# POOL splits seven weight units after DVE's low parts of the stage instead of as soon as the slot is free

**Trace summary.** How to read it: one execution, slowest core, us unless ns; L and a number is a source line. 1 busy time by engine, 2 the same in 40 slices (tenths; PEclk the granted TensorE clock), 3 DMA queues, 4 the chain that set the end, 5 groups by cost and what they waited for, 6 DMA issues and landing times.

```text
span 1840.2 us, 23095 instructions
## 1 busy us (share of the span) xinstructions
PE 1604.1 (87%) x8839; PEld 1225.3 (67%) x8839; DVE 1001.3 (54%) x1749; ACT 420.1 (23%) x798; POOL 328.4 (18%) x198
## 2 busy tenths in 40 slices
PE   1798877786989799979987999977999998599998
PEld 0677767666757677867765788866767656365665
DVE  6777677777963762384264666773245314641222
ACT  2422111222311220120113332333225001311121
POOL 2101012052210111012010122120211100003554
PEclk9899999997989899989997999988999999789999
DMA  3213223441230010001020010110101230555332
GB/s 109 96 37 108 84 96 118 138 131 36 81 129 0 24 40 24 1 23 42 11 80 24 23 46 24 47 46 1 46 24 71 89 117 20 204 187 164 48 66 36
DMA packets 51266, 123.72 MB, mean 67 GB/s; under 512 B 8003, under 2 KB 28378, under 8 KB 44151
## 3 DMA queue, kind: packets, MB, share of 16 engines
q1 hardware_dynamic: 14735, 66.64, 10.2%
q10 hardware_dynamic: 26570, 45.35, 7.0%
q0 software_dynamic: 9856, 10.28, 3.3%
HBM read 92.71 MB, written 40.22 MB: 72 GB/s over the span
## 4 chain that ended last, share of the span: by engine, by line
PE 73%; DVE 13%; DMA 7%; issue 3%; ACT 2%; DVEq 1%; PEld 0%; SPq 0%; POOL 0%; PEldq 0%; POOLq 0%; ACTq 0%
PE ps L598 8%; PE ps L599 8%; PE ps L600 8%; DMA arena<-d_kv 4%; PE ps L656 4%; PE ps L2143 4%; PE ps L658 4%; PE ps L609 4%; PE ps L2846 4%; PE ps L610 3%; PE ps L611 3%; PE ps L898 3%; PE ps L2820 3%; PE ps L787 2%; DMA arena<-d_w 1%
## 5 line engine op out<-in xcount | busy, mean ns | idle before, releaser
L2702 POOL CAST wslot<-arena 128x2048 fp32r<-128x2048 f32 x29 | 57.8, 1995 | 1093.7 <-PEq L2788 1072.0
L598 PE MATMUL ps<-wslot,XH 128*125 128x512 f32 (+2 forms) x560 | 216.1, 386 | 8.6 <-DVE XL L1364 7.0
L599 PE MATMUL ps<-wslot,XH 128*125 128x512 f32 (+2 forms) x560 | 213.4, 381 | 0.0
L600 PE MATMUL ps<-wslot,XL 128*125 128x512 f32 (+2 forms) x560 | 213.0, 380 | 0.0
L609 PE MATMUL ps<-XH,wslot 128*128 128x500 f32 (+1 forms) x336 | 124.0, 369 | 33.7 <-DVE XL L1364 31.9
L2704 POOL TENSOR_TENSOR wslot<-arena,wslot 128x2048 fp32r<-128x2048 f32 x29 | 135.0, 4655 | 2.3
L2143 PE MATMUL ps<-arena 125*128 x1330 | 96.5, 228 | 40.5 <-DVE arena L2398 31.5
L598 PEld LDWEIGHTS ps<-wslot,XH 128*125 128x125 f32 x560 | 105.4, 188 | 35.8 <-DVE XL L1364 8.7
L656 PE MATMUL ps<-CTr,Hhi 125*128 125x500 f32 (+1 forms) x360 | 125.0, 361 | 0.0
L610 PE MATMUL ps<-XH,wslot 128*128 128x500 f32 (+1 forms) x336 | 123.0, 366 | 0.0
L611 PE MATMUL ps<-XL,wslot 128*128 128x500 f32 (+1 forms) x336 | 121.8, 363 | 0.0
(11 more groups left out here) (427 smaller groups left out, 3096.2 us busy)
## 6 DMA issues: line engine op xcount, KB each, us to landing
arena<-in_units SPq DMA_DIRECT2D x29, 1024.0 KB, 4.8
arena<-in_units SPq DMA_DIRECT2D x8, 2048.0 KB, 12.2
d_w<-arena ACTq DMA_DIRECT2D x10, 625.0 KB
d_wt<-arena ACTq DMA_DIRECT2D x10, 625.0 KB, 4.0
rows<-in_rows ACTq DMA_DIRECT2D x22, 256.0 KB, 3.9
d_kv<-V SPq DMA_DIRECT2D x20, 250.0 KB
arena<-d_kv SPq DMA_DIRECT2D x20, 250.0 KB
arena<-d_wt ACTq DMA_DIRECT2D x2, 2441.4 KB
```

The lines of the kernel that those rows point to most:

```text
L598: pe.matmul(o, lhsT=xh[:, k, s], rhs=H4[:, k, 0:nw], start=k == 0, stop=False, skip_group_check=True)
L599: pe.matmul(o, lhsT=xh[:, k, s], rhs=L4[:, k, 0:nw], start=False, stop=False, skip_group_check=True)
L600: last = pe.matmul(o, lhsT=xl[:, k, s], rhs=H4[:, k, 0:nw], start=False, stop=k == K - 1, skip_group_check=True)
```

**Timings so far.**

| what | us |
|---|---|
| median of 3 runs (lowest, highest) | 1845.51 (1834.01, 1851.74) |
| the profiled execution, and its span | 1841.88, 1840.2 |
| busy: PE, DVE, ACT, POOL | 1604.1, 1001.3, 420.1, 328.4 |
| mean granted TensorE clock | 0.949 |
| POOL: one cast of a unit (L2702), one subtraction (L2704), means of 29 | 1.995, 4.655 |
| starts of POOL's casts of units 5, 7, 8, 9 | 422.54, 498.03, 533.77, 628.91 |
| starts of POOL's casts of units 10, 12, 13, 15 | 675.67, 789.26, 836.11, 955.20 |
| DVE, one instruction at most other places: L1358, L1348, L1394 | 0.75, 0.16, 0.68 |
| TensorE, ten row jobs of a unit (wr1: first start 675.75; evacuations 2.8 apart) | about 28 |

**Task.**

```python
def sage_conv(x, src, dst, Wp, bp, Wl, bl, Wr):
    h = relu(x @ Wp.T + bp)
    agg = segment_sum(h[src], dst) / maximum(cnt, 1.0)[:, None]
    return agg @ Wl.T + bl + x @ Wr.T

x = relu_ln(sage_conv(x, src, dst, Wp0, bp0, Wl0, bl0, Wr0), g0, be0)
x = relu_ln(sage_conv(x, src, dst, Wp1, bp1, Wl1, bl1, Wr1), g1, be1)
x = sage_conv(x, src, dst, Wp2, bp2, Wl2, bl2, Wr2)
# beside it: xm = ln(src + attn, g1, be1); ln(xm + relu(xm @ W1 + b1) @ W2 + b2, g2, be2)
# after it:  gate (top 2 of 8), then 8 experts of two products each
```

**Modification.** Before the cast of seven units POOL gets one more wait. For units 5, 9, 12 and 15 it waits until the last turned tile of stage t1, t3, t4 or t5 has left its PSUM bank, which is `low_cols` of tile 9. For units 7, 10 and 13 it waits until all ten low parts of the hidden rows of graph layer 0, 1 or 2 are written. Nothing else is altered.

```diff
                 elif u > 4:
                     pool.wait_ge(w_used, u - 1)
+                if u in (5, 9, 12, 15):
+                    mx_evacuated(pool, ({5: "t1", 9: "t3", 12: "t4", 15: "t5"}[u], NT - 1))
+                elif u in (7, 10, 13):
+                    pool.wait_ge(h_low_ready, NT * (u // 3 - 1))
                 pool.tensor_copy(wH[unit_slot(u)], wraw).then_inc(pool_seq, 1)
                 pool.wait_ge(pool_seq, u + 1)
                 pool.tensor_tensor(wL[unit_slot(u)], wraw, wH[unit_slot(u)].bitcast(F32),
                                    ALU.subtract).then_inc(w_ready, 1)
```

**Outcome.** Run time went down by 1.2%.

The kernel after the change took 1819.64 us, median of 4 runs (1816.79 to 1824.39), against 1841.6 us before, median of 4 (1834.01 to 1851.74). The ratio is 0.9877, 95% interval 0.9848 to 0.9907. The profiled execution has a span of 1817.8 us against 1840.2, and a mean granted clock of 0.959 against 0.949.

A forecast was written before the change was run, and what follows sets the result against it. Where the change acts, TensorE was taken to wait for DVE. Gains of 25 us on the chain, less 3 at wr1 and wr2 and small held work, gave net about 21 us and 1824 us, range 1810 to 1838.

The forecast's parts named there:

- gains at five places: Places where a DVE instruction lasts until POOL's subtraction ends and TensorE waits: moving the splits gains 25 us, all on the chain.
- a price of 3: Units 9 and 12, split late, are needed right away: wr1 and wr2 wait 1 to 2 us each, 3 together.
- The stop is POOL's reading: DVE instructions reading two SBUF operands seem to stand still while POOL splits: 0.16 to 0.75 us elsewhere, longer in five places.
- An operand in PSUM saves an instruction from it: DVE instructions with one operand in PSUM do not stand still while POOL splits; no size given.
- t1 (the turned rows for fu): At unit 5's split, DVE instructions of 2.77 + 4.89 us become about 1.4, which gives 6.2 us.
- this give-back: DVE work behind the moved splits (low parts of the hidden columns, the gate) is held, with little on the chain.
- End of layer 0's hidden rows: Before the aggregation: 4.91 us become 0.6 and the instruction before loses 1.3, together 5.5 us.
- The detour: Layer 0's hidden rows: unit 8 collides but isn't held; unit 7 goes first through the one raw buffer, pushing it back.
- a little slow clock: Shorter TensorE gaps may save a little time at slow clock; no size given.
- t3, t4 and t5: At t3 and t4 4.36 us become 0.16, with a small instruction before 4.5 each; at t5 4.3 us.
- the feared long stop: Late splits of 9 and 12 stop TensorE longer, the clock falls, held work gives back the rest: about 1850 us; slower 0.03.
- The holds of units 10 and 13: Holding these two units frees only DVE time that TensorE doesn't wait for; no gain counted.

**Why the prediction was right.**

The main cause: POOL's split of a weight unit (a cast and a subtraction, which read SBUF) stops DVE instructions that read two operands from SBUF, and in five places such an instruction was what TensorE waited for. With the splits moved away, the stretch from the first feed-forward product (fu) to the end of the first expert (the cast of unit 16) took 589.4 us instead of 613.2, 23.8 less. The forecast was 25 us of gains at five places less a price of 3 and a little more, net 21 us and 1824 us; measured were 1819.6 against 1841.6. Place by place the gains were 25.0 us and the price 2.3; 1.1 us more came from a higher clock that the change is not shown to have brought.

- *The stop is POOL's reading.* The forecast took this from one instruction of 0.16 to 0.75 us that lasted up to 4.9 us. In a kernel with all the holds that does the split a first time at the old places, and again behind the hold, all five long instructions came back and the stretch grew to 615.4 us; with fills of 5.5 us, which only write SBUF, in place of the first split it stayed at 589.3. Both kernels load and release the units as late as the changed one, so the later readiness is not the gain.
- *An operand in PSUM saves an instruction from it.* The timeline of the kernel after, while POOL splits unit 9:

```profile
660.68 4.57 POOL L2708 TENSOR_TENSOR wslot<-arena,wslot 128x2048 fp32r<-128x2048 f32 x1
661.14 0.69 DVE L1390 TENSOR_TENSOR V<-ps,rows 125x512 f32<-125x512 f32 x1 [2.59 <-PE ps L600]
661.74 4.06 DVE L1394 SCALAR_TENSOR_TENSOR Hlo_head<-V,Hhi 125x512 fp32r<-125x512 f32 x1
```

  L1390 reads PSUM and one row from SBUF and takes its usual 0.69 us within the subtraction; L1394 reads two SBUF tiles and lasts until just after the subtraction ends at 665.25. The Trainium skill (SBUF — State Buffer, section "Who interferes with whom") states that a DVE instruction with two SBUF inputs contends with a GpSimd (POOL) instruction that reads SBUF, not with one that only writes it. This case's traces agree: L1394 took 4.06 us beside the subtraction and 0.69 beside the fill.
- *t1 (the turned rows for fu): 6.2 us forecast, 6.0 measured, in part by luck.* TensorE's wait ahead of the second group of row tiles fell from 9.3 to 3.1 us, which is the 6.2. Behind it two changes cancelled. The moved split of unit 5 now holds the last low parts of the hidden columns for 3.92 us, and TensorE then waits 2.1 us for DVE: from the third group's first product to the cast of unit 6 it was 23.00 us before (446.18 to 469.18) and 25.79 after (442.66 to 468.45). The forecast had put this give-back at little; it was 2.8 us. But the second group's products took 8.36 us instead of 10.96, at a granted clock of 1.00 instead of 0.74, and that is not shown to come from the shorter wait: with the four holds behind the turned tiles alone the wait was 2.75 us and they took 9.92. In all, the t1 stretch took 50.6 us with unit 7's hold alone, where both stops still stood, and 46.2 and 47.0 in two other kernels without them, so its gain is known to some 2 us only.
- *End of layer 0's hidden rows: 5.5 forecast, 5.4 measured.* The detour was right: what collided there was unit 8's split, and holding unit 7 moved it, since both pass through one raw buffer. With this hold alone the stretch from the edge counts to the aggregation fell to 37.7 us as with all seven; with only the four holds behind the turned tiles it was 43.05 again.
- *A further 1.1 us in the aggregation's first products is not the change's, as far as the runs show.* The forecast allowed for "a little slow clock" saved behind shorter gaps. From the aggregation's first product to its first with the heavy rows (L662) passed 11.77 us before, at a granted clock of 0.76, and 10.70 after, at 0.85, and TensorE's wait ahead of them was 7.6 us before and 2.2 after. But with the four holds behind the turned tiles alone that wait was 7.57 us and the products took 10.57, at 0.86.
- *t3, t4 and t5 (the turned rows of layers 1 and 2 and of the gate): 4.5, 4.5 and 4.3 forecast, 4.5, 4.5 and 4.6 measured.* For t3 this is counted from that first product with the heavy rows to the first product of wp1 (87.71 us before, 83.23 after).
- *The price: 1 to 2 us each at wr1 and wr2 forecast, 1.2 and 1.1 measured; the difference was right, its two terms were not.* The forecast set 6.1 us, from the last low part of t3 to the first product of wr1, against 7.2 for the late split. But the low part that it read, at 669.02 us in the kernel before, is the first of two:

```profile
668.94 1.25 DVE L1364 TENSOR_TENSOR XL<-ps,XH 128x500 fp32r<-128x500 f32 x2
```

  The last one ends at 670.19, so there were 5.56 us until 675.75. The late split took 6.76 us, from the end of the last low part (658.55) to the first product of wr1 (665.31). Both terms were about half a microsecond too large, and the errors cancelled, which is luck. TensorE waited 2.9 us in all for the two late subtractions, so the feared long stop, with 1850 us, did not come.
- *The holds of units 10 and 13 bring nothing.* The forecast had them free DVE time that nobody waits for; in fact they never act. Units 9 and 12 are now split so late that the loads behind them land (670.09 and 827.10 us) after the last low part of the hidden rows is written. Without these two holds, and without that of unit 7, the stretch from the end of wr1 to the end of wr2 took 157.01 us, with all seven 157.04.
- *The gate behind t5 is held too* (L1619 takes 3.36 us), but from the gate's first product to the cast of unit 16 it was 58.72 us before and 58.59 after: off the chain.

The other 1.4 us between the stretch (23.8) and the spans (22.4) is no part of the change: ahead of it the profiled execution after was 5.30 us later, behind it 3.87 us earlier. Of these 3.87, 3.1 lie in the products of the output's base rows, which ran at a granted clock of 0.95 instead of 0.86.

**What to carry to other kernels.**

When one DVE instruction in a row of equal ones is recorded at several times its length, look at whether it ends with a POOL instruction that reads SBUF; if TensorE waits there, move POOL's work behind it, into a stretch where DVE reads PSUM. Count the price in the same rows: work that POOL does late must still end before its reader comes, and here the 5.6 us of slack were 1.1 to 1.2 us short. Count slack from the last of the instructions that the late work waits for; the chain may show an earlier one. A hold in front of a shared raw buffer moves the units behind it as well, so look for the unit whose split collides and hold that one or the one before it. And look for the same sign once more in the kernel after: here one stop, of 4.36 us at the split of unit 23, was left on the chain.

**What the runs showed of the hardware.**

- The stop goes both ways. In the kernel before, DVE began an instruction of two SBUF operands at 1281.54 us; POOL's cast, 1.90 us elsewhere, began at 1285.03 and ended at 1288.79, 1.76 us after DVE was done:

```profile
1281.54 5.49 DVE L1730 TENSOR_TENSOR arena<-arena,rows 125x5120 f32<-125x5120 f32 x1
1285.03 3.76 POOL L2702 CAST wslot<-arena 128x2048 fp32r<-128x2048 f32 x1 [51.20 <-PEq L2788]
```

- A fill is not wholly harmless: the one-operand TENSOR_SCALAR of L1336, 0.17 us elsewhere, lasted 0.53 us in the kernel with the fills, until 627.84, where the fill ended at 627.82, and again 0.53 us at t4. A one-operand RECIPROCAL within the same fill, at 623.95, took its usual 0.16 us.
- The granted clock of the same products scatters between executions of one kernel. In three traces of the kernel that splits twice the products of the output's base rows took 36.64, 36.67 and 49.21 us, at 0.86, 0.86 and 0.62; in the traces before and after they took 36.63 at 0.86 and 33.50 at 0.95. The 12.6 us between the longest and the shortest of the one kernel are over half of the whole gain of the change.
